# A third PSUM bank for the two products of an expert MLP, on eight cores

### What does this kernel compute?

```python
for k in range(TOP_K):
    mask = jax.nn.one_hot(topi[..., k], E, dtype=h.dtype)
    acc = jnp.zeros_like(h)
    for e, (w1, b1, w2, b2) in enumerate(expert_params):
        hm = h * mask[..., e:e + 1]
        acc = acc + (_gelu(_gelu(hm) @ w1 + b1) @ w2 + b2)
    out = out + acc * gate[..., k:k + 1]
out = out + 0.1 * (_gelu(_gelu(h) @ shared_w1 + shared_b1) @ shared_w2 + shared_b2)
out = out @ up_w + up_b
out = out + (_gelu(x) @ core_w + core_b)
```

### Which lines change?

The two small bf16 PSUM tensors used for transposes become whole banks of 128 x 512 fp32, of which the transposes see a bf16 view. In the experts' block one of them joins the banks of the first product and the other those of the second, so that each goes round three banks; a tile waits for the eviction of the tile three before it. The evictions' own waits stay. The first tile of the block waits for the end of the last use of the small tensors. The correction stage also goes round three banks.

```diff
-    pbf = [stx.enter_context(nc.psum_tensor(f"pbf{i}", [128, 128], BF16))
+    pbx = [stx.enter_context(nc.psum_tensor(f"pbx{i}", [128, 512], F32))
            for i in range(2)]
+    pbf = [t.bitcast(BF16)[:, 0:128] for t in pbx]
...
+            eb1 = [pb[0], pb[1], pbx[0]]
+            eb2 = [pb[2], pb[3], pbx[1]]
...
                         sc.activation(Uv(hcl)[:, th * 512:th * 512 + 512],
-                                      pb[ztg % 2][:], AF.Gelu,
+                                      eb1[ztg % 3][:], AF.Gelu,
...
+                                if first_tile:
+                                    te.wait_ge(dvb.h, F2["dvb"])
+                                    first_tile = False
-                                if ztg >= 2:
-                                    te.wait_ge(acb.h, F2["acb"] + ztg - 1)
+                                if ztg >= 3:
+                                    te.wait_ge(acb.h, F2["acb"] + ztg - 2)
                                 for lc in range(8):
                                     mm = te.matmul(
-                                        pb[ztg % 2][:, 0:512],
+                                        eb1[ztg % 3][:, 0:512],
...
-                            if mtg >= 2:
-                                te.wait_ge(dva.h, F2["dva"] + mtg - 1)
+                            if mtg >= 3:
+                                te.wait_ge(dva.h, F2["dva"] + mtg - 2)
                             for hcl in range(g["nch"]):
-                                mm = te.matmul(pb[2 + mtg % 2][:, 0:512],
+                                mm = te.matmul(eb2[mtg % 3][:, 0:512],
...
-                                    dst, pb[2 + mtg % 2][:],
+                                    dst, eb2[mtg % 3][:],
...
+            cb3 = [pb[0], pb[1], pbx[0]]
...
-                        if i >= 2:
-                            te.wait_ge(dvb.h, dvb_b + i - 1)
-                        te.matmul(pb[i % 2][:, 0:512],
+                        if i >= 3:
+                            te.wait_ge(dvb.h, dvb_b + i - 2)
+                        te.matmul(cb3[i % 3][:, 0:512],
```

More of the change, by code:

```diff
@@ L1044, in _ @@
                 first_ph = True
+                first_tile = True
                 for e_ in sch:
@@ L1130, in _ @@
                                 fl = v.scalar_tensor_tensor(
-                                    dst, pb[2 + mtg % 2][:],
+                                    dst, eb2[mtg % 3][:],
                                     0.1, dst, ALU.mult, ALU.add)
                             elif g["e"] == 0 and g["hc0"] == 0:
-                                fl = v.tensor_scalar(dst, pb[2 + mtg % 2][:],
+                                fl = v.tensor_scalar(dst, eb2[mtg % 3][:],
                                                      wgt[:, ti * 8 + g["e"]:
@@ L1175, in _ @@
                         dst = accv(ti)[:, lh * 512:lh * 512 + 512]
-                        v.tensor_tensor(dst, dst, pb[i % 2][:], ALU.add
+                        v.tensor_tensor(dst, dst, cb3[i % 3][:], ALU.add
                                         ).then_inc(dvb.h, 1)
@@ L1203, in _ @@
                                   start=True, stop=False)
-                        te.matmul(pb[i % 2][:, 0:512], onr[0:1, 0:128],
+                        te.matmul(cb3[i % 3][:, 0:512], onr[0:1, 0:128],
                                   wslv(0)[0:1, lh * 512:lh * 512 + 512],
```

### What does the profiler show before the change?

How to read it: one execution, slowest core, us unless ns; L and a number is a source line. 1 busy time by engine, 2 the same in 40 slices (tenths; PEclk the granted TensorE clock), 3 DMA queues, 4 the chain that set the end, 5 groups by cost and what they waited for, 6 DMA issues and landing times. The chain is left out here.

```text
span 3742.8 us, 30017 instructions; the slowest of 8 cores (3714.5 to 3742.8 us)
## 1 busy us (share of the span) xinstructions
PE 2187.8 (58%) x8926; PEld 834.9 (22%) x8926; DVE 768.7 (21%) x1681; ACT 735.8 (20%) x1243; POOL 260.7 (7%) x692
## 2 busy tenths in 40 slices
PE   0457642277181666666666666666666666653981
PEld 0123221132030222222222222222222222211430
DVE  1111235514702110101111111111111110121127
ACT  0222420031033111111111111111111111103420
POOL 0000000000000111111101111111111111000000
PEclk9978765589595999989999999999999998975995
DMA  4211310063021222222222222222222222101422
GB/s 140 87 45 58 88 36 1 1 173 97 19 72 37 82 90 90 90 90 90 90 73 84 76 78 73 77 80 90 90 90 90 90 90 90 62 1 59 135 76 90
DMA packets 213226, 287.48 MB, mean 77 GB/s; under 512 B 27713, under 2 KB 179265, under 8 KB 213068
## 3 DMA queue, kind: packets, MB, share of 16 engines
q1 hardware_dynamic: 210764, 277.17, 24.0%
q0 software_dynamic: 2304, 8.39, 0.8%
HBM read 277.08 MB, written 8.39 MB: 76 GB/s over the span
## 5 line engine op out<-in xcount | busy, mean ns | idle before, releaser
L1057 PE MATMUL pb<-arE,wsl 128*128 128x512 bf16 x2688 | 707.9, 412 | 380.4 <-ACT arF L1029 309.5
L1078 PE MATMUL pb<-arB,arF 128*128 128x512 bf16 x2688 | 630.5, 378 | 331.7 <-DVE arC L1139 268.4
L1139 DVE SCALAR_TENSOR_TENSOR arC<-pb,wgt,arC 128x512 f32<-128x512 f32 x304 | 226.5, 750 | 1637.6 <-PE pb L1078 1596.6
L1029 ACT ACTIVATE arF<-pb,b1all 128x512 bf16<-128x512 f32 x336 | 228.0, 685 | 1564.9 <-PE pb L1057 1520.1
L1057 PEld LDWEIGHTS pb<-arE,wsl 128*128 128x128 bf16 x2688 | 254.9, 102 | 831.9 <-issue 621.3
L1078 PEld LDWEIGHTS pb<-arB,arF 128*128 128x128 bf16 x2688 | 240.2, 97 | 722.1 <-issue 478.0
L1012 POOL CAST wsl<-stg 128x256 bf16<-128x256 f32 x672 | 252.0, 400 | 2109.8 <-DMA stg<-w 1628.4
L1038 ACT ACTIVATE arB<-w2st 128x1024 bf16<-128x1024 f32 x168 | 176.4, 1050 | 110.8 <-DMA w2st<-w 104.3
L530 PE MATMUL pb<-arA,wsl 128*128 128x512 bf16 x512 | 130.1, 422 | 61.5 <-DVE arB L569 44.0
L1355 PE MATMUL pb<-arC,wsl 128*128 128x512 bf16 x512 | 120.4, 390 | 48.9 <-ACT tscr L1324 48.9
L346 PE MATMUL pb<-wsl,arA 128*128 128x512 bf16 x256 | 61.0, 393 | 144.6 <-ACT wsl L321 144.6
(11 more groups left out here) (142 smaller groups left out, 1241.3 us busy)
## 6 DMA issues: line engine op xcount, KB each, us to landing
stg<-w SPq DMA_DIRECT2D x640, 128.0 KB, 3.4
w2st<-w SPq DMA_DIRECT2D x160, 512.0 KB, 4.5
w2st<-xt SPq DMA_DIRECT2D x32, 512.0 KB, 4.5
stg<-wqt SPq DMA_DIRECT2D x128, 128.0 KB, 2.6
stg<-wot SPq DMA_DIRECT2D x128, 128.0 KB, 3.0
stg<-core_w SPq DMA_DIRECT2D x128, 128.0 KB, 2.7
w2st<-xt POOLq DMA_DIRECT2D x16, 512.0 KB, 5.2
stg<-down_w SPq DMA_DIRECT2D x64, 128.0 KB, 2.4
```

The costliest lines, as they stand in the source:

```text
L1029: sc.activation(Uv(hcl)[:, th * 512:th * 512 + 512], pb[ztg % 2][:], AF.Gelu, bias=b1all[:, bcol:bcol + 1]).then_inc(acb.h, 1)
L1057: mm = te.matmul(pb[ztg % 2][:, 0:512], wslv(sg % 2)[:, lc * 256 + k2 * 128: lc * 256 + k2 * 128 + 128], gTv(lc)[:, th * 512:th * 512 + 51 ...
L1078: mm = te.matmul(pb[2 + mtg % 2][:, 0:512], Uv(hcl)[:, ti * 128:(ti + 1) * 128], w2g(hcl)[:, lh * 512:lh * 512 + 512], start=(hcl == 0), s ...
L1139: fl = v.scalar_tensor_tensor(dst, pb[2 + mtg % 2][:], wgt[:, ti * 8 + g["e"]: ti * 8 + g["e"] + 1], dst, ALU.mult, ALU.add)
```

### What were the times without the change?

| | |
|---|---|
| median of 3 runs | 3838.99 us (3767.24 to 3896.72) |
| profiled execution | 3744.32 us |
| its span, slowest core | 3742.8 us |
| span of the eight cores | 3714.5 to 3742.8 us |
| TensorE matmul busy | 2187.8 us, 58% |
| VectorE, ScalarE, GpSimd busy | 768.7, 735.8, 260.7 us |
| mean DMA rate of the core | 77 GB/s |

### Faster or slower?

Change in run time: -14.6%.

The changed kernel takes 3211.26 us (median of 9 runs, 3205.57 to 3350.38), the kernel before 3767.38 us (median of 10, 3747.10 to 3896.72). The ratio is 0.8537, 95% interval 0.8517 to 0.8556: 14.6% less, about 551 us. The median of before is now lower than the 3838.99 us of its first three runs, since by their times two of those (3838.99 and 3896.72 us) were among the runs in which the cores of a die are slowed, and the ratio leaves such runs out.

A forecast was written before the change was run, and what follows sets the result against it. TensorE was taken as bound by its hand-over of PSUM banks, not its matmuls. 315 + 155, about 470 us, off 3743 us profiled, or from a median of 3839 to about 3350 us; predicted 3340 us, range 3230 to 3450.

The forecast's parts named there:

- The second product: Experts' second product: 14 of 16 tiles save about 1.1 us each, 15 us a group, about 315 us.
- The first product: Experts' first product: gains 7 to 8 us a group of the 14.7 us waited for ScalarE, about 155 us.
- The correction stage: Correction stage: only 16 small tiles, a gain under 15 us.
- The other side: First product: loads stretch it, half-clock tiles cost 700 us, ending near 3900 us; chance slower by over 2%: 0.01.

### Why was the prediction right in its mechanism and short in its sum?

**The main cause.** The experts' hidden columns go through in 21 groups, each with a first and a second product, and each product fills PSUM tile by tile. Before, an eviction could start only when the next tile was complete, and with two banks the tile after that could start only when the eviction was over. Tile and eviction stood in line, 2.89 us a tile in the second product where it is 1.73 us after. A third bank takes the eviction out of that line. With the third bank given to the second product alone the kernel takes 3402.1 us, with it given to the first product alone the ratio is 0.945, with both 0.8537 (3211.26 us beside 3767.38). With two banks as before, and only the evictions allowed to start at the end of their own tile, it takes 3214.7 us: the same gain without the bank.

**The second product: right, the term too small.** I forecast that 14 of a group's 16 tiles would go from 2.89 to about 1.8 us, 15 us a group and 315 us in all. The product lost 16.4 us a group (44.4 to 28.0), 344 us. The step that was off is the tile's new length: I took half of a two-tile row of 3.61 us, and so counted half of the extra time with which a row's last matmul ends. Start to start a tile takes 1.73 us in the trace after, 216 ns a matmul, and 14 x (2.89 - 1.73) = 16.2 us. Rounding 15.4 us a group down to 15 lost another 8 us in all. The Trainium skill, "TensorE: Matmul & The Clock Gate", section "Wait — 56ns, not 53.3ns?", gives 215.7 ns start to start for 512 columns at the full clock, and the trace agrees.

**The first product: right, the term a little too small.** I forecast that the time won in the first weight slice would be lost again waiting for the second, and that the rest would return 7 to 8 us a group, 155 us. Measured: the fifth tile, the first of the second slice, starts at 12.5 us where it started at 12.2, so nothing of the first slice's gain is kept; the whole product falls from 52.2 to 43.8 us, 8.4 us a group, 177 us. The 7 to 8 us were put at about half of the 14.7 us a group waited for ScalarE, without a sum. On the slowest core of each profile that wait fell by 9.8 us a group (309.5 to 104.7 us in all), and the waits for weight slices took 2.6 of it back (70.9 to 124.9 us). The remaining 1.2 us of the 8.4 were not traced. With the third bank taken from this product alone its wait for the gelu is 309.1 us, as before (309.5).

**The correction stage.** I put it at under 15 us and then left it out of the sum. Its waits for the eviction fell from 13.5 to 0.4 us.

**The sum and its base.** Two steps failed. The terms gave 470 us, and the measured ones are 344 + 177 + 13 = 534 us: 64 us short. And for the forecast I took them off 3839 us, the median of three scattered runs (3767 to 3897), though the profiled execution stood at 3744 us. More runs put the kernel before at 3767 us, so that base was 72 us too high. Either error alone would have left the time inside my range of 3230 to 3450 us: from 3767 us my own terms give 3297 us, and from 3839 us the measured terms give 3305. Both put right give 3233 us, and the kernel measured 3211. The last 22 us are about what the median of before lies above its profiled execution (3744 us), from which the terms were read (3743 - 534 = 3209 us, and the profiled span after is 3214); why the timed runs of before were slower than the profiled one stays open. The forecast itself, 3340 us, is 29 us less than 3839 - 470 = 3369; my reasoning gives no term for that.

**The other side did not come.** The strongest case that I gave against a gain was that loads would stretch the first product and that longer waits would put more tiles at the half clock (1.2 GHz). Both effects are there and smaller than the gain. The waits for weight slices took 2.6 us a group more. The w2 casts waited 168.0 us for their loads, 63.7 us more than before. Matmuls beyond the full clock's pace cost the first product about 3.2 us a group after and 2.2 before (mean of eight cores, time of each tile over 1.73 us). The windows below are of the kernel after (window; length; busy us of PE, PEld, DVE, ACT, POOL; granted clock; DMA share; GB/s; PEld is TensorE's weight loads). TensorE waits 7.8 us for the second slice in the first line. The 16 matmuls after that wait stand in the second, at a granted clock of 0.63, so partly at the 1.2 GHz level; the third line follows:

```profile
2044.00:2058.70 14.70, 6.85 (x31) 2.93 (x31) 0.30 (x2) 5.01 (x6) 1.59 (x4) 0.90 0.48 133
2058.70:2064.00 5.30, 5.18 (x16) 1.99 (x17) 0.00 (x0) 1.51 (x2) 1.50 (x4) 0.63 0.66 191
2064.00:2081.00 17.00, 9.95 (x42) 3.89 (x42) 0.00 (x0) 7.54 (x11) 4.57 (x12) 0.86 0.74 203
```

**What now bounds the first product.** With 128 matmuls at 216 ns it would take 27.6 us; it takes 43.8. With each w2 load but a group's last one place later in the load queue, the wait ahead of the second slice goes (the fifth tile starts at 6.8 us and not 12.5) and the kernel takes 3160.9 us, 50 us or 1.6% less, about half of what I expected. The remainder goes, as far as the trace shows, to the pace of the loads, 267 GB/s with the DMA engines 87% busy in the middle of the product; no run changed that pace. Whether more staging buffers, or w2 loads spread into the second product, would take it further wasn't tried.

### What carries over to other kernels?

When the trace shows tile, eviction, tile, eviction in line, read two waits and not one: when the eviction may start, and what the next tile waits for. Removing the delay of the eviction and adding a bank are worth the same here (3214.7 and 3211.3 us), and the first needs no PSUM. Two banks sufficed where an eviction (0.75 us in the second product) is shorter than a tile (1.73 us); a longer eviction was not tried. For the new length of a tile take start to start in a dense stretch, not the duration of a row. And take the gain off the time of the execution whose trace was read, rather than off the median of a scattered few.

### What did the runs show of the hardware?

An eviction that waits only for the increment of its own tile's last matmul starts 1.7 us sooner than one that waits for the next tile: the first one of a second product starts 2.00 us after its tile does (two banks, 2000.19 to 2002.19) and not 3.72 us (three banks, 2012.32 to 2016.04). The second product then runs 126 recorded matmuls in 27.79 us. The Trainium skill, "PSUM — Partial Sum Buffer", section "Engine vs sequencer instructions", says that an increment attached to the matmul itself marks its completion. The kernel before waited one tile longer than this asks for, and the run on two banks agrees in its times: its first eviction starts 0.11 us after the 1.89 us that a tile's row lasts.

With eight cores loading weights, one core's 16 DMA engines moved 267 GB/s over 21.6 us at a busy share of 0.87. The mean over the whole span of the changed kernel, 89 GB/s, hides such stretches, and the kernel before, with a mean of 77 GB/s, has them too: one of its cores (5) moved 279 GB/s at a share of 0.86 from 2620 to 2640 us. No run shows where the limit lies; another core (4) of the run with the later w2 loads moved 284 GB/s over 20 us.
